# Cross-attention and a routed expert layer: an earlier plan, list blanks filled slot by slot, the mask by matmul, entry weights from raw exponentials

## The chip, the cores and the metric

The kernel runs on one core of a Trainium2 chip, written in Bass: each engine has its own instruction stream and every wait on a semaphore is written out. The metric is the device time of one execution in microseconds.

## What is computed

`x` is 16 batches of 112 tokens of 512 numbers, `ctx` 16 batches of 375 rows. Each token is normalised, attends to the rows of its batch that the mask allows, and the readout is added to it. Then a layer of 64 experts (512 to 2 x 192 to 512) is added, eight experts a token, with weights from a softmax; an expert that is only a second choice is replaced by the most similar first choice.

```python
scores = jnp.einsum('bsd,bmd->bsm', hidden_states, memory_tokens) * scale
scores = jnp.where(memory_mask[:, None, :], scores, neg_inf)
...
top_val, top_idx = lax.top_k(probs, TOP_K)
top_val = top_val / jnp.clip(top_val.sum(-1, keepdims=True), 1e-12)
...
replace = secondary_mask & ~primary_mask & (best_sim >= THRESH)
mapping = jnp.where(replace, best_primary, jnp.arange(E))
...
hact = jax.nn.silu(gate) * up
```

## The kernel before, in words

**First phase** (`phase1`, L363): slots n = -3 to 20, and in each slot every engine works on several batches at different lags (`batches`, L369). In slot s SyncE loads x of batch s+3, its mask, ctxT of s+2 and ctx of s+1, and stores batches s-2 and s-3. TensorE, in the order of L1191, turns the probabilities of s-1, multiplies the scores of s, reads out s-1, spreads s-4, turns the normalised rows of s-2 and s+1, multiplies the router logits of s-2 and the places of s-3. VectorE (`slot`, L815) runs place_entries of s-4, top of s-3, the norm of s+1 and the second norm of s-2 by turns, one instruction of each chain at a time (`taking_turns`, L355); then score of s, resid of s-1 and publish of s-4. Every link of a chain waits for the one before it (`Chain`, L320).

**score** (L703) scales the scores out of PSUM and adds a mask tile that ACT makes from a loaded mask broadcast over 112 rows (`mask_add`, L994), then takes the maximum; ACT's `exp_scores` (L1012) reads the sum from SBUF.

**top** (L738) finds the eight best experts of each token (keys in `key8`), copies the first four into `key4`, behind which four sentinels stand, and marks both sets with match_replace. **place_entries** (L758) normalises the exponentials, sums them over the chosen experts, inverts the sum, turns a token's places in the lists into eight entries and picks their weights by comparing and summing over 8 x 64. **spread** (L1167) distributes entries over 128 partitions, **publish** (L782) writes them into slot8 and token, and GpSimd's **enter** (L606) scatters them into `list_table` in DRAM by seven indirect DMAs a batch. The lists are filled with blanks beforehand: SyncE's `fill` in slot 1 (L446: zero rows, then five blocks of 128 blanks for all experts, two DMAs a block), the other ten blocks in slots 2 to 7.

**The plan** runs after all slots: four matmuls of totals (L1196), the chains replaceable, ranks and remap on VectorE (L893), a product with the permutation (L1203), the row of experts in the order of their sizes (`static_rows`, L864). On it (`PLAN_STATIC`, L480) SyncE waits before it loads any weights: w1 of units 0 and 1, w2 of unit 0; then it waits for all entries (`tabled`, L518), loads four lists, and after them w1 of unit 2 and w2 of unit 1.

**Second phase**: 63 experts as units of two or three tiles of up to 128 tokens, the largest first, then overflow units. GpSimd gathers a unit's tokens through its list, TensorE turns them, ACT and VectorE split tokens and weights into high and low parts (`w1_low`, L936; `x_low`, L927), gate_up needs all low parts of its unit (L1232), and results are scattered back with an add.

## Time and profile before

| | us |
|---|---|
| median of 3 runs | 859.49 (858.67 to 861.8) |
| the profiled execution, its own time | 857.27 |
| its span, first to last instruction | 855.5 |
| TensorE busy | 688.9 (81%) |
| VectorE busy | 570.2 (67%) |
| GpSimd busy | 515.6 (60%) |
| ScalarE busy | 459.7 (54%) |

The mean granted TensorE clock is 0.907 of full speed. The profile's busy shares are averages over phases that have different limits, so what a change in one phase is worth has to be read from that phase.

### The profile page before, as it was taken

What the parts mean: (1) busy time and instruction counts of PE and PEld (TensorE: products, weight loads), DVE (VectorE), ACT (ScalarE), POOL (GpSimd) and SP (SyncE); (2) the same over time, 40 slices, a digit from 0 to 9 for tenths busy, and PEclk for the clock granted to TensorE, in tenths of its full rate; (3) what the DMA queues carried; (4) which work ended last, traced back from release to release, by engine and by line L of the source; (5) the groups of instructions that cost most, each with busy time, mean ns of one, the idle gap of its engine ahead of it and who ended that gap; (6) DMA issues with size and microseconds to landing.
All of it is one profiled execution on the core that took longest, in us unless ns stands there. A gap on an engine that the chain in (4) does not pass through costs nothing. (4 is left out here: it accounts for less than half of the span.)

```text
span 855.5 us, 15366 instructions
## 1 busy us (share of the span) xinstructions
PE 688.9 (81%) x4262; PEld 564.0 (66%) x4262; DVE 570.2 (67%) x1371; ACT 459.7 (54%) x900; POOL 515.6 (60%) x461
## 2 busy tenths in 40 slices
PE   4767779973118999999999898999989898998750
PEld 2434445542107999988888888887878788787630
DVE  3676998976316777666776777777776776776720
ACT  3524444431005666677767676767667676666620
POOL 5024666676634578788776666666666666666440
PEclk9987997875557999999999999999999999999965
DMA  8999994651066799999999999999999999999557
GB/s 258 305 317 304 315 363 156 210 197 38 6 195 196 165 245 248 240 233 246 234 249 266 244 271 248 256 238 250 250 246 239 242 237 249 228 232 255 122 105 162
DMA packets 111302, 193.77 MB, mean 227 GB/s; under 512 B 35722, under 2 KB 37642, under 8 KB 109809
## 3 DMA queue, kind: packets, MB, share of 16 engines
q1 hardware_dynamic: 78018, 129.43, 49.6%
q0 software_dynamic: 33200, 63.37, 36.0%
q8 instruction: 35, 0.57, 0.3%
q14 instruction: 49, 0.40, 0.1%
HBM read 144.06 MB, written 59.38 MB: 238 GB/s over the span
## 5 line engine op out<-in xcount | busy, mean ns | idle before, releaser
L1241 PE MATMUL bank<-xh,w1h 128*128 128x256 f32 (+7 forms) x768 | 228.3, 297 | 20.6 <-DVE h L916 10.9
L1243 PE MATMUL bank<-xh,w1l 128*128 128x256 f32 (+7 forms) x768 | 219.5, 286 | 0.0
L1242 PE MATMUL bank<-xl,w1h 128*128 128x256 f32 (+7 forms) x768 | 219.4, 286 | 0.0
L630 POOL DMA_INDIRECT xg<-normed_tokens,list x145 | 158.3, 1092 | 64.7 <-issue 48.7
L614 POOL DMA_INDIRECT list_table<-token,slot x112 | 113.4, 1012 | 106.7 <-DVE token L789 73.7
L1241 PEld LDWEIGHTS bank<-xh,w1h 128*128 128x128 f32 x768 | 146.4, 191 | 26.3 <-issue 26.1
L639 POOL DMA_INDIRECT out_rows<-ys,list x73 | 115.8, 1586 | 72.5 <-ACT ys L1065 55.3
L639 POOL DMA_INDIRECT second_sum<-ys,list x70 | 112.3, 1604 | 66.8 <-ACT ys L1065 42.8
L1242 PEld LDWEIGHTS bank<-xl,w1h 128*128 128x128 f32 x768 | 146.9, 191 | 0.0
L1243 PEld LDWEIGHTS bank<-xh,w1l 128*128 128x128 f32 x768 | 146.6, 191 | 0.0
L933 DVE TENSOR_TENSOR xl<-bank,xh 128x448 fp32r<-128x448 f32 (+3 forms) x145 | 84.2, 617 | 90.1 <-ACT xh L1072 53.3
L939 DVE TENSOR_TENSOR w1l<-raw,w1h 128x1536 fp32r<-128x1536 f32 x65 | 114.4, 1761 | 37.1 <-ACT w1h L1077 30.4
L1055 ACT CAST hh<-h 128x512 fp32r<-128x512 f32 (+6 forms) x64 | 39.0, 610 | 151.7 <-DVE h L916 80.7
L1077 ACT CAST w1h<-raw 128x1536 fp32r<-128x1536 f32 x65 | 97.5, 1499 | 32.7 <-DMA raw<-in_w 32.7
L1223 PE MATMUL bank<-ident,xg 112*128 112x112 f32 (+3 forms) x580 | 77.1, 268 | 32.9 <-DMA xg<-normed_tokens,list 22.2
L1223 PEld LDWEIGHTS bank<-ident,xg 112*128 112x128 f32 (+3 forms) x580 | 63.3, 144 | 52.2 <-issue 23.1
L1065 ACT ACTIVATE ys<-bank,list 112x512 f32<-112x512 f32 (+3 forms) x143 | 89.3, 680 | 2.9 <-PE bank L1259 2.9
L1072 ACT CAST xh<-bank 128x448 fp32r<-128x448 f32 (+3 forms) x145 | 70.8, 537 | 23.1 <-issue 16.0
L924 DVE TENSOR_TENSOR hl<-h,hh 128x512 fp32r<-128x512 f32 (+6 forms) x64 | 43.6, 681 | 46.9 <-issue 32.8
L1136 PE MATMUL bank<-ctxT_s,xnT 128*112 128x375 f32 x128 | 56.0, 592 | 12.0 <-DMA ctxT_s<-in_ctxT 10.8
L1254 PE MATMUL bank<-w2h,hh 128*112 128x512 f32 (+3 forms) x144 | 57.6, 400 | 5.5 <-DVE hl L924 5.5
L1256 PE MATMUL bank<-w2h,hl 128*112 128x512 f32 (+3 forms) x144 | 57.4, 399 | 0.0
(211 smaller groups left out, 1146.4 us busy)
## 6 DMA issues: line engine op xcount, KB each, us to landing
raw<-in_w SPq DMA_DIRECT2D x195, 256.0 KB
raw<-in_w2a SPq DMA_DIRECT2D x65, 256.0 KB
ctxT_s<-in_ctxT SPq DMA_DIRECT2D x16, 768.0 KB
ctx_s<-in_ctx SPq DMA_DIRECT2D x16, 768.0 KB
raw<-in_w2b SPq DMA_DIRECT2D x65, 128.0 KB
list_table<-blank SPq DMA_DIRECT2D x30, 256.0 KB
second_sum<-zeros SPq DMA_DIRECT2D x18, 256.0 KB
x_in<-in_x SPq DMA_DIRECT2D x16, 224.0 KB
```

The costliest lines, as they stand in the source:

```text
L614: pool.indirect_dma_start(table, bass.IndirectOffsetOnAxis(ap=slot8[b.four][:, k:k + 1], axis=0), token[b.four][:, k, :], None).then_inc(t ...
L630: pool.indirect_dma_start(xg[u.on(XGS)][0:u.m, t, :], None, normed, bass.IndirectOffsetOnAxis(ap=lists[u.on(LISTS)][0:u.m, t, 0:1], axis=0 ...
L639: pool.indirect_dma_start((out, second)[u.sums()], bass.IndirectOffsetOnAxis(ap=lists[u.on(LISTS)][0:u.m, t, 0:1], axis=0), ys[u.on(2)][0: ...
L933: v.tensor_tensor(xl[u.on(2)][:, :, part], turned(u, t), xh[u.on(2)][:, :, part].bitcast(F32), ALU.subtract).then_inc(xl_s, 1)
L939: v.tensor_tensor(w1l[u.on(2)][:].rearrange("p c f -> p (c f)"), raw1[u.on(RAW1)][:], w1h[u.on(2)][:].rearrange("p c f -> p (c f)").bitcas ...
L1065: a.activation(ys[u.on(2)][0:u.m, t, :], y_bank(u, t)[0:u.m, :], ACT.Copy, scale=of_row).then_inc(ys_s, 1)
L1072: a.copy(xh[u.on(2)][:, :, t * u.m:(t + 1) * u.m], turned(u, t)).then_inc(xh_s, 1)
L1077: a.copy(w1h[u.on(2)][:].rearrange("p c f -> p (c f)"), raw1[u.on(RAW1)][:]).then_inc(w1h_s, 1)
L1223: mm = pe.transpose(turned(u, t)[:, c, :], xg[u.on(XGS)][0:u.m, t, c * P:(c + 1) * P], ident[0:u.m, 0:u.m])
L1241: pe.matmul(bank[m][:, 0:W], wh, mh, start=(c == 0), stop=False)
L1242: pe.matmul(bank[m][:, 0:W], wh, ml, start=False, stop=False)
L1243: mm = pe.matmul(bank[m][:, 0:W], wl, mh, start=False, stop=(c == DK - 1))
```

## The change

- **Early plan.** The four matmuls of totals are issued in slot 18 on TensorE, behind places and ahead of spread, and spread moves to the end of every slot. In slot 19 VectorE runs place_entries of batch 15 by turns with replaceable, ranks and remap.
- **Staged blanks.** Two fills (one block) in each of slots 0 to 14, in five groups with a semaphore each; enter waits for group i at batches 0, 3, 6, 10 and 13. The rows of padding in out, normed and second_sum are dropped, and with them their zero fills; the overflow scatter has a bounds check in their place.
- **The mask.** One load of 16 x 375 bytes, one conversion on ACT to 0 or -1e30 in bf16, and for each batch a bf16 matmul of 16 rows that writes the batch's mask into the score bank before the scores are added. The scale goes into ACT's copy of xnT. The maximum and the exponential read PSUM; scores of the next batch wait for the exponential.
- **Weights.** Entry weights are picked from raw exponentials, summed over the eight entries, and divided by that sum, clipped at 1e-12 of the whole.
- **Sentinels.** They stand in front of the eight keys in one tile, so that the copy into `key4` goes.
- **Order.** w1 of unit 2 and w2 of unit 1 are loaded ahead of the wait for the entries and of the lists; unit 0's w1_low is ahead of its x_low.

```diff
+GROUPS = 5
...
-NEAR = 640
...
-ROWS = TOK + PADS
...
-        mask_s = [sb1(f"mask_s{i}", [T, M], U8) for i in range(MASKS)]
+        mask_s = sb1("mask_s", [B, M], U8); masked = sb1("masked", [B, M], BF16); of_batch = sb1("of_batch", [B, B, T], BF16)
...
-        madd = two1("madd", [T, M])
...
-        sc = two1("scores", [T, M])
...
-        key8 = sb1("key8", [T, TOPK])
-        key4 = sb1("key4", [T, TOPK])
+        key8 = sb1("key8", [T, NSENT + TOPK])
...
-        einv = sb1("einv", [T, 1]); pm = sb1("pm", [T, E]); s8 = sb1("s8", [T, 1])
-        s8c = sb1("s8c", [T, 1]); s8i = sb1("s8i", [T, 1])
+        s8 = sb1("s8", [T, 1]); s8c = sb1("s8c", [T, 1]); s8i = sb1("s8i", [T, 1])
...
-            FILL_AT, FAR_AT = 1, range(2, 8)
...
-            def load_mask(b):
-                wait(sp, madd_s, b.n - MASKS + 1)
-                sp.dma_start(mask_s[b.on(MASKS)][:], mask[b.n:b.n + 1].broadcast_to([T, M])).then_inc(mask_in[b.on(MASKS)], 16)
...
-            def fill_lists(i, done):
+            def fill_lists(i):
...
+                done = filled[i // (FILLED // BLANKS // GROUPS)]
...
-            def fill(b):
...
-                sp.wait_ge(const_pool, 2)
-                for i in range(PADS // P):
-                    sp.dma_start(out[TOK + i * P:TOK + (i + 1) * P, :], zeros[:, 0:D]).then_inc(filled, 16)
-                    sp.dma_start(normed[TOK + i * P:TOK + (i + 1) * P, :], zeros[:]).then_inc(filled, 16)
-                sp.wait_ge(const_pool, 2 + PADS // BLANKS)
-                for i in range(NEAR // BLANKS):
-                    fill_lists(i, filled)
-                sp.dma_start(table[PAD_LIST:PAD_LIST + BLANKS].rearrange("(o n) c -> o (n c)", o=1),
-                             blank[0:1].rearrange("o n c -> o (n c)")).then_inc(filled, 16)
...
-                    for i in range(CLEAR_AT.index(s.n) * ROWS // P // len(CLEAR_AT), (CLEAR_AT.index(s.n) + 1) * ROWS // P // len(CLEAR_AT)):
+                    for i in range(CLEAR_AT.index(s.n) * TOK // P // len(CLEAR_AT), (CLEAR_AT.index(s.n) + 1) * TOK // P // len(CLEAR_AT)):
...
-                batches(s, (-3, load_x), (-3, load_mask), (-2, load_ctxT), (-1, load_ctx))
+                batches(s, (-3, load_x), (-2, load_ctxT), (-1, load_ctx))
...
-                if s.n == FILL_AT:
-                    fill(s)
-                if s.n in FAR_AT:
-                    far = (FILLED - NEAR) // BLANKS
-                    for i in range(far * FAR_AT.index(s.n) // len(FAR_AT), far * (FAR_AT.index(s.n) + 1) // len(FAR_AT)):
-                        fill_lists(NEAR // BLANKS + i, far_filled)
+                if s.n == 0:
+                    sp.wait_ge(const_pool, 2 + PADS // BLANKS)
+                    sp.dma_start(table[PAD_LIST:PAD_LIST + BLANKS].rearrange("(o n) c -> o (n c)", o=1),
+                                 blank[0:1].rearrange("o n c -> o (n c)")).then_inc(filled[0], 16)
+                if 0 <= s.n < FILLED // BLANKS:
+                    fill_lists(s.n)
...
+            sp.dma_start(mask_s[:], mask[:]).then_inc(mask_in, 16)
...
+            load_w1(Unit(2))
+            load_w2(Unit(1))
...
-            load_w1(Unit(2))
-            load_w2(Unit(1))
...
-                nc.gpsimd.memset(key4[:, SELK + i:SELK + i + 1], float(i + 1)).then_inc(const_pool, 1)
+                nc.gpsimd.memset(key8[:, i:i + 1], float(i + 1)).then_inc(const_pool, 1)
...
-                if b.n == 0:
-                    pool.wait_ge(filled, FILLS * 16)
-                if b.n == NEAR // T:
-                    pool.wait_ge(far_filled, (FILLED - NEAR) // BLANKS * 2 * 16)
+                for i in range(GROUPS):
+                    if b.n == i * (FILLED // GROUPS) // T:
+                        pool.wait_ge(filled[i], ((FILLED // BLANKS // GROUPS) * 2 + (i == 0)) * 16)
...
-                                        ys[u.on(2)][0:u.m, 0, :], None, compute_op=ALU.add).then_inc(scattered[u.sums()], 16)
+                                        ys[u.on(2)][0:u.m, 0, :], None, compute_op=ALU.add, bounds_check=TOK - 1, oob_is_err=False
+                                        ).then_inc(scattered[u.sums()], 16)
...
-                dve.wait_ge(madd_s, b.n + 1)
...
-                yield from ch.link(v.scalar_tensor_tensor(sc[b.par][:], bank[1][0:T, 0:M], SCALE, madd[b.par][:], ALU.mult, ALU.add))
-                yield from ch.link(v.tensor_reduce(nmax[b.par][:], sc[b.par][:], AX, ALU.max, negate=True), tell=True)
+                yield from ch.link(v.tensor_reduce(nmax[b.par][:], bank[1][0:T, 0:M], AX, ALU.max, negate=True), tell=True)
...
-                yield from ch.link(v.max(key8[:], k[:, 0:E]))
...
-                yield from ch.link(v.tensor_copy(key4[:, 0:SELK], key8[:, 0:SELK]))
-                yield from ch.link(v.match_replace(rest[:, 1, 0:E], key8[:], k[:, 0:E], 5.0))
-                yield from ch.link(v.match_replace(rest[:, 0, :], key4[:], k[:], 5.0))
+                yield from ch.link(v.max(key8[:, NSENT:], k[:, 0:E]))
...
+                yield from ch.link(v.match_replace(rest[:, 1, 0:E], key8[:, NSENT:], k[:, 0:E], 5.0))
+                yield from ch.link(v.match_replace(rest[:, 0, :], key8[:, 0:TOPK], k[:], 5.0))
...
-                yield from ch.link(v.reciprocal(einv[:], esum[b.par][:]))
-                yield from ch.link(v.scalar_tensor_tensor(pm[:], eall[b.par][:], einv[:], mk[b.par][:, 1, :], ALU.mult, ALU.mult))
-                yield from ch.link(v.tensor_reduce(s8[:], pm[:], AX, ALU.add))
-                yield from ch.link(v.tensor_scalar(s8c[:], s8[:], 1e-12, None, ALU.max))
-                yield from ch.link(v.reciprocal(s8i[:], s8c[:]))
...
-                yield from ch.link(v.tensor_tensor(of_entry[:], of_entry[:], pm[:].unsqueeze(1).to_broadcast(wide), ALU.mult))
+                yield from ch.link(v.tensor_tensor(of_entry[:], of_entry[:], eall[b.par][:].unsqueeze(1).to_broadcast(wide), ALU.mult))
...
+                yield from ch.link(v.tensor_reduce(s8[:], w8[:], AX, ALU.add))
+                yield from ch.link(v.scalar_tensor_tensor(s8c[:], esum[b.par][:], 1e-12, s8[:], ALU.mult, ALU.max))
+                yield from ch.link(v.reciprocal(s8i[:], s8c[:]))
...
-            def slot(s):
-                Chain.start_again(dve)
-                taking_turns(s, (4, place_entries), (3, top), (-1, norm_and_scale), (2, renormed_x))
-                taking_turns(s, (0, score))
-                if s.n == 0:
-                    constants()
-                taking_turns(s, (1, resid))
-                taking_turns(s, (4, publish))
...
-            phase1(dve, slot)
...
-            dve.wait_ge(plan_ps, 1)
-            turns(replaceable(), ranks(), remap())
+            def slot(s):
+                Chain.start_again(dve)
+                if s.n == TOTALS_AT + 1:
+                    dve.wait_ge(plan_ps, 1)
+                    turns(place_entries(s - 4), replaceable(), ranks(), remap())
+                else:
+                    taking_turns(s, (4, place_entries), (3, top), (-1, norm_and_scale), (2, renormed_x))
+                taking_turns(s, (0, score))
+                if s.n == 0:
+                    constants()
+                taking_turns(s, (1, resid))
+                taking_turns(s, (4, publish))
...
+            dve.wait_ge(const_pool, 1)
+            v.tensor_copy(of_batch[:], ident[0:B, 0:B].unsqueeze(2).to_broadcast([B, B, T])).then_inc(of_batch_s, 1)
+            phase1(dve, slot)
...
+            w1_low(Unit(0))
...
-            w1_low(Unit(0))
...
-            def mask_add(b):
...
-                act.wait_ge(mask_in[b.on(MASKS)], (b.nth(MASKS) + 1) * 16)
-                wait(act, c_score, (b.n - 1) * SCORE)
-                a.activation(madd[b.par][:], mask_s[b.on(MASKS)][:], ACT.Copy, scale=NEG, bias=-NEG).then_inc(madd_s, 1)
...
-                a.activation(pr[b.par][:, 0:M], sc[b.par][:], ACT.Exp, bias=nmax[b.par][:],
+                a.activation(pr[b.par][:, 0:M], bank[1][0:T, 0:M], ACT.Exp, bias=nmax[b.par][:],
...
-                a.copy(xnT[b.par][:], bank[0][:, 0:DK * T].rearrange("p (c t) -> p c t", c=DK)).then_inc(xnT_sb, 1)
+                a.activation(xnT[b.par][:], bank[0][:, 0:DK * T].rearrange("p (c t) -> p c t", c=DK), ACT.Copy, scale=SCALE).then_inc(xnT_sb, 1)
...
+            act.wait_ge(mask_in, 16)
+            a.activation(masked[:], mask_s[:], ACT.Copy, scale=NEG, bias=-NEG).then_inc(masked_s, 1)
...
-                                          (-1, mask_add), (1, rough(rough_c, c_resid, RESID, rstd_c))))
+                                          (1, rough(rough_c, c_resid, RESID, rstd_c))))
...
-                wait(pe, c_score, b.n * SCORE)
+                wait(pe, probs_sb, b.n)
+                if b.n == 0:
+                    pe.wait_ge(masked_s, 1)
+                    pe.wait_ge(of_batch_s, 1)
+                pe.matmul(bank[1][0:T, 0:M], of_batch[:, b.n, :], masked[:], start=True, stop=False)
...
-                                   start=(c == 0), stop=(c == DK - 1))
+                                   start=False, stop=(c == DK - 1))
...
+            def totals():
...
+                pe.wait_ge(c_top, B * TOP)
+                pe.matmul(bank[0][0:E, 0:E], ones_b[0:T, 0:E], run[0][:, 0, :], start=True, stop=True)
+                pe.matmul(bank[0][0:E, 64:80], run[0][:, 0, :], ones_b[0:T, 0:16], start=True, stop=True)
+                pe.matmul(bank[0][0:E, 80:96], run[0][:, 1, :], ones_b[0:T, 0:16], start=True, stop=True)
+                pe.matmul(bank[0][0:E, 128:192], ones_b[0:T, 0:E], run[0][:, 1, :], start=True, stop=True).then_inc(plan_ps, 1)
...
-                stages(s)
...
-            stages = (lambda s: batches(s, (1, turn_probs), (0, scores), (1, readout), (4, spread), (2, turn_xn2),
-                                         (-1, turn_xn), (2, logits), (3, places)))
+                batches(s, (1, turn_probs), (0, scores), (1, readout), (2, turn_xn2), (-1, turn_xn), (2, logits), (3, places))
+                if s.n == TOTALS_AT:
+                    totals()
+                batches(s, (4, spread))
...
-            pe.wait_ge(c_top, B * TOP)
-            pe.matmul(bank[0][0:E, 0:E], ones_b[0:T, 0:E], run[0][:, 0, :], start=True, stop=True)
-            pe.matmul(bank[0][0:E, 64:80], run[0][:, 0, :], ones_b[0:T, 0:16], start=True, stop=True)
-            pe.matmul(bank[0][0:E, 80:96], run[0][:, 1, :], ones_b[0:T, 0:16], start=True, stop=True)
-            pe.matmul(bank[0][0:E, 128:192], ones_b[0:T, 0:E], run[0][:, 1, :], start=True, stop=True).then_inc(plan_ps, 1)
...
-FILLS = 2 * PADS // P + NEAR // BLANKS * 2 + 1
...
+TOTALS_AT = B + 2
...
```

## Rows read from the trace of the kernel before

**Rows 1.** The page, costliest groups: VectorE's subtraction for w1l.

```profile
L939 DVE TENSOR_TENSOR w1l<-raw,w1h 128x1536 fp32r<-128x1536 f32 x65 | 114.4, 1761 | 37.1 <-ACT w1h L1077 30.4
```

**Rows 2.** Windows: stretch, length, PE PEld DVE ACT POOL busy (instructions), clock, DMA, GB/s.

```profile
57.00:197.00 140.00, 113.62 (x470) 67.23 (x468) 116.74 (x530) 55.69 (x160) 85.99 (x84) 0.84 0.77 252
197.00:262.00 65.00, 15.36 (x70) 11.01 (x69) 25.60 (x112) 7.08 (x13) 37.99 (x39) 0.51 0.32 92
262.00:855.00 593.00, 524.03 (x3584) 465.13 (x3584) 395.27 (x591) 373.97 (x669) 378.94 (x282) 0.97 0.94 229
...
150.00:160.00 10.00, 8.28 (x43) 5.01 (x42) 9.26 (x43) 4.97 (x14) 6.70 (x7) 1.00 0.57 177
160.00:170.00 10.00, 10.00 (x35) 6.24 (x33) 9.32 (x45) 5.09 (x14) 6.39 (x8) 0.66 0.73 260
```

**Rows 3.** Timeline of VectorE: start, us, instruction, [idle before, releaser].

```profile
38.80 0.16 DVE L762 RECIPROCAL einv<-esum 112x1 f32<-112x1 f32 x1
...
43.29 0.69 DVE L681 BATCH_NORM_STATS2 st_a<-x_in 112x6 f32<-112x512 f32 x1 [4.18 <-DMA x_in<-in_x]
...
57.22 0.17 DVE L762 RECIPROCAL einv<-esum 112x1 f32<-112x1 f32 x1
...
152.02 0.17 DVE L762 RECIPROCAL einv<-esum 112x1 f32<-112x1 f32 x1
...
162.85 0.17 DVE L762 RECIPROCAL einv<-esum 112x1 f32<-112x1 f32 x1
...
196.70 0.16 DVE L762 RECIPROCAL einv<-esum 112x1 f32<-112x1 f32 x1
...
223.19 0.17 DVE L787 TENSOR_SCALAR slot<-bank 128x7 int32<-128x7 f32 x1 [1.12 <-PE bank L1174]
...
235.93 0.28 DVE L865 CAST prow<-bank 1x128 int32<-1x128 f32 x1 [2.21 <-PE bank L1205]
```

**Rows 4.** Groups of VectorE, 150 to 171 us: busy us, mean ns, idle.

```profile
L710 DVE SCALAR_TENSOR_TENSOR scores<-bank,madd 112x375 f32<-112x375 f32 x2 | 1.1, 548 | 0.0
L711 DVE TENSOR_REDUCE nmax<-scores 112x1 f32<-112x375 f32 x2 | 1.1, 544 | 0.1
...
L763 DVE SCALAR_TENSOR_TENSOR pm<-eall,einv,mk 112x64 f32<-112x64 f32 x2 | 0.6, 278 | 0.0
...
L764 DVE TENSOR_REDUCE s<-pm 112x1 f32<-112x64 f32 x2 | 0.4, 209 | 0.0
...
L748 DVE COPY key<-key 112x4 f32<-112x4 f32 x2 | 0.3, 159 | 0.0
```

**Rows 5.** Timeline of TensorE, four stretches.

```profile
31.58 2.69 PE L1136 MATMUL bank<-ctxT_s,xnT 128*112 128x375 f32 x8
...
141.96 4.94 PE L1136 MATMUL bank<-ctxT_s,xnT 128*112 128x375 f32 x8
...
202.18 0.61 PE L1173 MATMUL bank<-entry,ident 112*128 112x14 f32 x2 [5.06 <-DVE last L779]
...
262.37 0.69 PE L1241 MATMUL bank<-xh,w1h 128*128 128x384 f32 x1 [0.49 <-issue]
```

**Rows 6.** Timeline of GpSimd, the last entries of the lists.

```profile
216.53 0.99 POOL L614 DMA_INDIRECT list_table<-token,slot  x1 [1.81 <-issue]
...
233.19 0.97 POOL L614 DMA_INDIRECT list_table<-token,slot  x1 [0.30 <-issue]
```

**Rows 7.** Timeline of SyncE's queue after the plan.

```profile
237.22 3.67 SPq L506 DMA_DIRECT2D raw<-in_w  x6
...
243.64 4.22 SPq L499 DMA_DIRECT2D list<-list_table  x4
```

**Rows 8.** DMA view, 0 to 130 us: all packets, one group of issues.

```profile
DMA packets 14391, 40.34 MB, mean 310 GB/s; under 512 B 4274, under 2 KB 5073, under 8 KB 13419
...
ctxT_s<-in_ctxT SPq DMA_DIRECT2D x14, 768.0 KB
```

**Rows 9.** Waits, 0 to 230 us: total us, times, longest.

```profile
ACT probsT L981 <- remote: 11.9, 2, 7.2
```

More of the change, by code:

```diff
@@ L73 @@
 W1_PART = DK * 2 * F // W1_PARTS
-XS, CTXS, MASKS, STORED = 6, 3, 4, 3
+XS, CTXS, STORED = 6, 3, 3
 assert STATIC == E - 1
@@ L148, in program @@
     table = nc.dram_tensor("list_table", (PAD_LIST + BLANKS, LINE), I32, kind="Internal").ap()
-    second = nc.dram_tensor("second_sum", (ROWS, D), F32, kind="Internal").ap()
-    normed = nc.dram_tensor("normed_tokens", (ROWS, D), F32, kind="Internal").ap()
+    second = nc.dram_tensor("second_sum", (TOK, D), F32, kind="Internal").ap()
+    normed = nc.dram_tensor("normed_tokens", (TOK, D), F32, kind="Internal").ap()
     with ExitStack() as stack:
@@ L284, in program @@
         const_pool = sem("const_pool"); const_dve = sem("const_dve"); const_in = sem("const_in")
-        filled = sem("filled"); far_filled = sem("far_filled")
+        filled = sems("filled", GROUPS)
         x_in = sems("x_in", XS); ctxT_in = sems("ctxT_in", CTXS); ctx_in = sems("ctx_in", CTXS)
-        mask_in = sems("mask_in", MASKS)
+        mask_in = sem("mask_in"); masked_s = sem("masked_s"); of_batch_s = sem("of_batch_s")
         x1_out = sems("x1_out", STORED); xn2_out = sems("xn2_out", STORED)
-        c_norm = sem("c_norm"); c_normed = sem("c_normed"); c_renorm = sem("c_renorm"); xn_s = sem("xn_s"); xn2_s = sem("xn2_s"); madd_s = sem("madd_s"); c_score = sem("c_score"); c_resid = sem("c_resid")
+        c_norm = sem("c_norm"); c_normed = sem("c_normed"); c_renorm = sem("c_renorm"); xn_s = sem("xn_s"); xn2_s = sem("xn2_s"); c_score = sem("c_score"); c_resid = sem("c_resid")
         c_top = sem("c_top"); c_place = sem("c_place"); c_slots = sem("c_slots")
@@ L622, in _ @@
                 pool.wait_ge(x1_out[i], stores * 16)
-            pool.wait_ge(cleared_sum, ROWS // P * 16)
+            pool.wait_ge(cleared_sum, TOK // P * 16)
             pool.wait_ge(c_plan, PLAN_STATIC)
@@ L1312 @@
     args = [nc.dram_tensor(k, a.shape, mybir.dt.from_np(a.dtype), kind="ExternalInput").ap() for k, a in data.items()]
-    args.append(nc.dram_tensor("out_rows", (ROWS, D), F32, kind="ExternalOutput").ap())
+    args.append(nc.dram_tensor("out_rows", (TOK, D), F32, kind="ExternalOutput").ap())
     program(nc, *args)
```

## The prediction

> **What bounds the kernel now.** I began with the windows by stage. The run has three stages. From 262 us to the end TensorE is busy 524.0 of 593 us at a granted clock of 0.97 [rows 2]: the experts' matmuls, which the change leaves alone, so whatever moves their first matmul moves the end by the same amount. That first matmul starts at 262.37 us [rows 5]. From 197 to 262 us everything is thin, TensorE busy 15.4 of 65 us at 0.51 [rows 2]: the tail of the list building, the plan, the first weights and lists. From 57 to 197 us VectorE is busy 116.7 of 140 us and TensorE 113.6 at 0.84 [rows 2]: attention and routing, one batch a slot. So the change is worth what it takes out of the first 262 us.
>
> Next the timeline of VectorE gives the slots. Each begins with the reciprocal of L762. Slot 4 runs from 38.80 to 57.22, 18.4 us, with a wait of 4.18 us for x in it [rows 3]; the twelve slots 5 to 16 take 57.22 to 196.70, 11.62 us each; the quiet one from 152.02 takes 10.83 us [rows 3], nearly all of it VectorE's own work. After slot 16 come three short slots; the last publish is at 223.19 and the static plan row at 235.93 [rows 3].
>
> GpSimd writes a batch's entries into the lists with seven indirect DMAs: thirteen steps between 216.53 and 233.19 [rows 6] make 1.28 us a step, 8.97 us a batch. It ends at 234.16 (233.19 and 0.97), 37.5 us after the end of slot 16. SyncE starts the weights at 237.22 only, when the plan row is there, and the lists at 243.64 [rows 7], 46.9 us after slot 16; the first expert matmul follows 18.7 us after the lists.
>
> **Step 1, the start.** The staged blanks take the burst of list fills (with eight zero fills of 256 KB, dropped altogether) out of slots 1 to 7 and put two fills into each of slots 0 to 14. SyncE is then not held before the loads of x and ctxT, so the wait of 4.18 us in slot 4 should go, and slot 4 is counted as an ordinary slot below. The sixteen mask loads become one small load; constants and loads are issued earlier by some us. The one-time copy of the batch selector stands on VectorE ahead of the first x, which it otherwise waits for: nothing, at worst 2 us. The mask matmul is not in the trace. A pass over 375 columns of f32 costs 2.69/8 = 0.34 us at full clock (0.62 at the lower one [rows 5]); below it is nothing. I take 0.3 in each slot, nearest to that row. It counts only in slots 1 to 3, where TensorE has no waits. Slot 4 begins at 37.0 us, between 35 and 40.
>
> **Step 2, the slot.** Taken off VectorE: the score add 0.55, the copy 0.16, pm 0.28, its sum 0.21 and three one-column instructions priced as the copy, 0.48 [rows 4]: 1.68 us. Put back at the end of the chain: an eight-column sum (0.21) and two one-column instructions (0.32), 0.53 us, in full, since the chain is alone there and each waits for the one before. Net 1.15. The bounds are 1.68 (the additions fill waits) and 0.3 (the removed ones ran interleaved, so at half price, 0.84 less 0.53). The maximum now reads PSUM: the row that reads it (L710, 548 ns) and the row that reads SBUF (L711, 544 ns) are alike [rows 4], so nothing. The Trainium skill, VectorE: DVE Perf Modes, section "The TRN2 errata", charges a PSUM source 62 cycles more than an SBUF one, an estimate of 0.06 us a slot; by it the sum below would be 0.8 us later, and the two rows do not bear it out.
>
> So the quiet slot of 10.83 becomes 9.7 (9.15 to 10.5). The mean slot has 0.79 us of stall on top (11.62 less 10.83): one ACT copy alone waits 7.2 us for nothing that the profile names [rows 9]. With the burst spread I keep half: 10.1 us. DMA does not forbid it: by 130 us 40.34 MB had moved at 310 GB/s, fourteen of the sixteen ctxT loads of 768 KB among them [rows 8], while VectorE was in slot 11, and 2.1 MB of zeros go. The rest, five loads of that size (two ctxT, three ctx) and the last stores, is some 6 MB, 20 us: everything can be in by 145 us. GpSimd's 8.97 us a batch lies below too. TensorE is the close one: 113.6/12 = 9.5 us a slot at a clock of 0.84, with the mask matmul 9.8. Below that a faster VectorE buys nothing.
>
> The order on TensorE changes with it: spread goes behind the transposes, logits and places. Those no longer wait for place_entries, but publish, behind spread, now waits for them, and place_entries begins with the product that needs places, whose wait stood five instructions later. At full clock both are in time; at the lower clock they come a us late. That is in the half stall that I keep. The wait of scores for probs_sb costs nothing: turn_probs, ahead of it, waits for the same. ACT loses the mask and gains nothing.
>
> Slots 4 to 16: 13 x 10.1 = 131.3, so slot 16 ends at 168.3 instead of 196.70.
>
> **Step 3, the tail and the plan.** From there to the last publish it took 27 us. The 5.06 us for which TensorE stood ahead of spread [rows 5] held back batch 15's logits: 3 us go, and 1 us of links. The plan's twenty instructions now take turns with place_entries of batch 15, ahead of its publish: at most 0.21 each [rows 4], 4.2, some in the chain's own waits; I add 3. The totals on TensorE stand ahead of batch 14's spread and wait for batch 15's top, which ends before batch 14's place_entries does: nothing, and VectorE finds them done a slot later. The last publish is 26 us after slot 16 (23 to 33; the upper end adds what the plan took alone, most of 12.7 us). GpSimd needs 4 x 8.97 = 35.9 us for the last four batches, so a publish before 26.9 is hidden.
>
> **Step 4, weights, then lists.** The plan row follows the last publish by some 2 us, so SyncE starts weights 28.5 us after slot 16, under GpSimd's last batch. But the loads of unit 2 and w2 of unit 1 now stand ahead of the lists: thirteen issues. Eight took 237.22 to 243.64, 0.8 each [rows 7]; thirteen take 10.4, to 38.9. The entries have landed by about 38 (2 us after GpSimd's end; between 0 and the 9.5 that the rows allow). Lists at 39 instead of 46.9.
>
> **Step 5, to the first matmul.** w1_low (1.76 us [rows 1]) moves ahead of x_low: it ran last before. The weights of unit 2 no longer travel with the first gathers: bounds 0 and 4.5 us, I take 2.5, the middle, as the same bytes still follow closely. 18.7 becomes 14.5 (12.5 to 18.7).
>
> **Sum.** 168.3 + 39 + 14.5 = 221.8 for the first expert matmul, instead of 262.4: 40.6 us less. The profiled execution took 857.27 us (span 855.5 and 1.8 around it), so 816.7; the median of the runs is 2.2 above it: 819.
>
> **The rivals.** *TensorE becomes the bound of the slot.* At 160 to 170 us it is busy 10.00 of 10 us at a clock of 0.66, at 150 to 160 us 8.28 at 1.00 [rows 2]: with the mask matmul the first is a slot of 11.2 us, 13 of them 145.6, the end 14.3 later: 833. For it: TensorE's 9.8 lies just beside VectorE's 9.7. Against it: a TensorE that never waits keeps its clock up. Chance 0.24.
>
> *The plan holds the last publish.* Most of its 12.7 us comes along: last publish at 33, weights to 46, lists at 46: 7 us later, 826. Chance 0.12.
>
> *The slots do not move* because something other than VectorE sets them (DMA latency, the unnamed stalls): 11.6 each, slot 4 with them. 38.8 + 13 x 11.6 = 189.6; gain 7.1 from slot 4 and 12.1 from steps 4 and 5: 840. Chance 0.05.
>
> *Better than that*: no stall, 13 x 9.7 from 36: slot 16 ends at 162.1, gain 46.8 against mine of 40.6: 813. The floor is GpSimd: publish of batch 0 at 45, sixteen times 8.97, then 3 and 14.5: 206, or 803. Chance 0.15.
>
> *Slower: TensorE's clock stays down.* The eight score matmuls take 2.69 us at 2.4 GHz and 4.94 where the lower level mixes in [rows 5], and between 197 and 262 us, with waits between all groups, the clock is at 0.51, the 1.2 GHz level [rows 2]. TensorE's slot is 9.5 x 0.84 = 8 us at full clock, 16.5 with the mask at 1.2 GHz: 37 + 214 = 251.5, first matmul at 305, 902. It decides where slot 16 ends after 262.4 - 53.5 = 208.9: from 13.2 us a slot, a mean clock under 8.3/13.2 = 0.63 in this stage. The Trainium skill, TensorE: Matmul & The Clock Gate, section "HAM oscillation", says that waits between groups of matmuls bring the lower clock back for each next group, which speaks against an order with a new wait in it. The trace agrees for the thin stage; where it is 0.84 it bears out only a part of the rule. Chance 0.04.
>
> **How the numbers follow.** My forecast has 0.40. The likeliest time is 819. The range goes from the floor, 803, up to 840, which takes in TensorE as the bound and the held publish; outside lie the slower case and half of the unmoved one, with some room for sums of bad ends: 2 in 10. A difference of 0.5% (4.3 us) is about what a measurement of this kernel can tell from none. Faster by more 0.95, same 0.01, slower 0.04.
>
> **What would show it.** Right: VectorE's slots near 10 us from slot 4 on, no wait for x in slot 4; batch 15's place_entries with the plan's instructions between; weights issued before GpSimd's last list entry; w1l before the first xl; first expert matmul near 222 us; from there to the end 593 us as before. Wrong: slots at 11 us with TensorE fully busy (the first rival); a last publish more than 27 us after slot 16, with GpSimd waiting for it (the second); or a stage of experts that is not 593 us long, which no term of mine holds.

## The result and the profile after

The changed kernel takes 845.8 us (842.8 to 847.6) beside 863.1 us of the kernel before on the same chip: a ratio of 0.980 (0.977 to 0.982). It is faster by some 17 us, not by 41. The profiled execution took 843.9 us. Its windows, with the columns of [rows 2]:

```profile
20.00:57.00 37.00, 35.64 (x165) 21.04 (x164) 29.62 (x133) 19.80 (x54) 5.74 (x6) 1.00 1.01 364
57.00:197.00 140.00, 109.06 (x453) 63.63 (x451) 104.75 (x482) 50.73 (x142) 88.68 (x88) 0.85 0.64 210
197.00:262.00 65.00, 22.45 (x110) 18.89 (x111) 23.73 (x77) 10.98 (x16) 35.85 (x35) 0.57 0.42 122
262.00:842.00 580.00, 511.75 (x3524) 454.28 (x3524) 386.90 (x579) 366.61 (x659) 374.51 (x277) 0.97 0.95 230
```

From 57 to 197 us the clock is what it was, TensorE, VectorE and ScalarE are less busy than before, and only GpSimd is a little busier (88.7 us, before 86.0). None of them is at a limit, so somebody waits. The timeline of VectorE shows where. L763 is publish, L743 the first instruction of the next slot, L829 the static plan row, L919 the first w1l:

```profile
39.55 0.23 DVE L743 TENSOR_TENSOR placed<-bank,mk 112x64 f32<-112x64 f32 x1 [0.49 <-PE bank L1144]
...
48.19 0.17 DVE L763 TENSOR_SCALAR slot<-bank 128x7 int32<-128x7 f32 x1 [0.21 <-PE bank L1154]
...
48.80 0.23 DVE L743 TENSOR_TENSOR placed<-bank,mk 112x64 f32<-112x64 f32 x1
...
137.14 0.15 DVE L706 TENSOR_SCALAR rstd_c_var<-mv_c 112x1 f32<-112x1 f32 x1
139.06 0.17 DVE L763 TENSOR_SCALAR slot<-bank 128x7 int32<-128x7 f32 x1 [1.77 <-remote]
...
184.48 0.23 DVE L743 TENSOR_TENSOR placed<-bank,mk 112x64 f32<-112x64 f32 x1
...
208.32 0.17 DVE L763 TENSOR_SCALAR slot<-bank 128x7 int32<-128x7 f32 x1 [1.19 <-PE bank L1154]
...
209.08 0.28 DVE L829 CAST prow<-bank 1x128 int32<-1x128 f32 x1
...
220.59 0.15 DVE L849 TENSOR_SCALAR prow<-bank 1x1 int32<-1x1 f32 x1 [8.11 <-remote]
...
221.60 1.74 DVE L919 TENSOR_TENSOR w1l<-raw,w1h 128x1536 fp32r<-128x1536 f32 x1
```

Slot 4, which ends before GpSimd's first scatter, takes 9.25 us (39.55 to 48.80). Slots 5 to 16 take 48.80 to 184.48, 11.31 us each (before 11.62). The mean hides that an ordinary slot did not become shorter: from publish to publish the median of the twelve is 11.17 us, before 10.87. The mean fell because the kernel before had one slot of 16.79 us and two of 12.8 and 13.2.

Ahead of publish VectorE stands still. "Remote" means that no instruction that moves the semaphore ended shortly before it moved. VectorE's waits, in us, times and longest: 33 us ahead of publish, and one in the plan:

```profile
DVE slot L763 <- remote: 24.2, 11, 3.1
DVE slot L763 <- PE bank L1154: 9.1, 5, 3.8
DVE prow L849 <- remote: 8.1, 1, 8.1
```

TensorE had been done. Its timeline at that place, then GpSimd's:

```profile
136.00 0.22 PE L1144 MATMUL bank<-run,minus 112*112 112x64 bf16 x1
...
136.27 0.37 PE L1154 MATMUL bank<-last,spread_to 112*128 112x14 f32 x2
136.49 0.58 PE L1097 MATMUL bank<-ident,probs 112*128 112x112 f32 x3
...
137.50 2.82 PE L1116 MATMUL bank<-ctxT_s,xnT 128*112 128x375 f32 x4
...
248.75 0.67 PE L1224 MATMUL bank<-xh,w1h 128*128 128x384 f32 x1
```

```profile
128.83 0.97 POOL L594 DMA_INDIRECT list_table<-token,slot  x1 [2.46 <-DVE token L765]
...
136.95 0.97 POOL L594 DMA_INDIRECT list_table<-token,slot  x1 [0.30 <-issue]
139.92 0.96 POOL L594 DMA_INDIRECT list_table<-token,slot  x1 [2.00 <-DVE token L765]
...
220.92 0.96 POOL L594 DMA_INDIRECT list_table<-token,slot  x1 [0.30 <-issue]
235.48 1.07 POOL L610 DMA_INDIRECT xg<-normed_tokens,list  x1 [13.60 <-DMA list<-list_table]
```

Spread (L1154) ends at 136.64; publish starts at 139.06. Besides spread it waits only for the scatters of four batches before, and those ended at 104.02. TensorE meanwhile works on. The trace also records when each semaphore moved, that is, when the update that an instruction makes at its end arrived. For the scatters that run from 128.83 to 137.92 us, worked out from those records:

```
update of       matmul ends   semaphore moves   later by
readout           131.37          131.38          0.01
turned xn         135.02          135.03          0.01
logits            135.83          136.10          0.27
places            136.21          138.98          2.77
spread            136.64          139.04          2.40
turned probs      137.08          139.09          2.01
```

The other slots look alike. For the scatters of batches 0 to 11, the last updates of the slot come 1.08 to 1.63 us after the end of GpSimd's last scatter, in one burst; that of the logits is sometimes let through sooner, up to 1.81 us ahead of that end, but late too. Updates of VectorE and ScalarE are never late by more than 0.07 us, nor are TensorE's in slot 4, before GpSimd has begun. So a slot is 0.85 us from publish to the first scatter, 9.09 for the seven, 1.14 to the burst: 11.08 from 127.98 to 139.06.

SyncE's queue has the second loss:

```profile
211.30 14.24 SPq L487 DMA_DIRECT2D raw<-in_w  x6
226.31 0.34 SPq L493 DMA_DIRECT2D raw<-in_w2a  x1
...
228.13 1.38 SPq L487 DMA_DIRECT2D raw<-in_w  x3
...
232.21 6.45 SPq L480 DMA_DIRECT2D list<-list_table  x6
```

The six w1 issues take 14.24 us, where they took 3.67 [rows 7]. From 212.7 to 224.7 us the instructions of SyncE's sequencer, register moves too, begin 0.70 to 0.73 us apart, or twice that; afterwards a register move is followed within 0.1 us. GpSimd's last scatter ends at 221.88.

### The profile page after: what moved, and what is told of

The parts are those of the page before. It is cut to its first block and busy times, and to the rows that moved or that the text cites. A ratio compares the mean times of both kernels' runs of the same rounds, so it can differ in the third digit from the quotient of the medians.

```text
span 842.1 us, 15268 instructions
## 1 busy us (share of the span) xinstructions
PE 688.6 (82%) x4278; PEld 563.3 (67%) x4278; DVE 556.1 (66%) x1308; ACT 454.7 (54%) x885; POOL 518.2 (62%) x461
## 5 line engine op out<-in xcount | busy, mean ns | idle before, releaser
L919 DVE TENSOR_TENSOR w1l<-raw,w1h 128x1536 fp32r<-128x1536 f32 x65 | 114.4, 1760 | 36.9 <-ACT w1h L1053 30.8
L1048 ACT CAST xh<-bank 128x448 fp32r<-128x448 f32 (+3 forms) x145 | 70.6, 536 | 33.3 <-PE bank L1206 26.9
L904 DVE TENSOR_TENSOR hl<-h,hh 128x512 fp32r<-128x512 f32 (+6 forms) x64 | 43.6, 682 | 46.9 <-issue 31.3
L1238 PE MATMUL bank<-w2l,hh 128*112 128x512 f32 (+3 forms) x144 | 57.3, 398 | 0.0
```

What stands on the lines that cost most here:

```text
L919: v.tensor_tensor(w1l[u.on(2)][:].rearrange("p c f -> p (c f)"), raw1[u.on(RAW1)][:], w1h[u.on(2)][:].rearrange("p c f -> p (c f)").bitcas ...
L1048: a.copy(xh[u.on(2)][:, :, t * u.m:(t + 1) * u.m], turned(u, t)).then_inc(xh_s, 1)
```

## Experiments

Publish to publish, slot 4 to slot 16, is called the slot; times are medians beside the kernel before on the same chip. before_five, more_updates, stores_behind, the two idle_matmuls and fewer_matmuls were executed once each, under the profiler, so their slots are read rather than their times.

**Is it the order on TensorE, or GpSimd?** Spread back at its old place:

```diff
-(1, readout), (2, turn_xn2), (-1, turn_xn), (2, logits), (3, places)) ... (4, spread)
+(1, readout), (4, spread), (2, turn_xn2), (-1, turn_xn), (2, logits), (3, places))
```

> The changed kernel with spread at its old place in TensorE's order (behind readout, ahead of turn_xn2); everything else as changed. In the changed kernel publish (L763) starts every 11.31 us from slot 4 to slot 16. Theory A (held updates): TensorE's semaphore updates at the end of a slot reach their waiters only about 1.1 us after the last of GpSimd's seven scatters of the batch before, so a slot is 0.85 + 9.07 + 1.2 = 11.1 us whatever the order of TensorE; moving spread frees publish but leaves place_entries waiting for the update of places, and the slot stays at 10.7 to 11.4 us, the time within 4 us of the changed kernel's. Theory B (order): publish waits because spread stands last; then the wait of publish goes, the slot falls to 9.7 to 10.2 us, and the time falls by 12 to 17 us.

The slot became 11.68 us, the time 856.0 (847.2 to 860.9), ratio 0.9998 (0.996 to 1.004): the gain was gone. The profiled execution is the fastest of the ten, 847.2 us, and shows only a part of that loss: its first expert matmul comes at 252.89, 4.1 us later than in the changed kernel. The wait of publish went, mostly to place_entries, as theory A said, and to the residual, which waits for readout (L1125):

```profile
DVE x L703 <- PE bank L1125: 13.4, 9, 2.7
DVE placed L743 <- remote: 12.8, 3, 5.1
DVE placed L743 <- PE bank L1144: 9.9, 9, 2.4
```

B falls; A underrated what the new place is worth. Then GpSimd's part alone, with five of a batch's seven scatters; the entries of the other two columns stay out of the lists:

```diff
-for k in range(ENTERS):
+for k in range(ENTERED):              # 5, also in the waits for the landings
     pool.indirect_dma_start(table, ... slot8[b.four][:, k:k + 1] ...
```

> The changed kernel with five of the seven scatters of a batch; the entries of the other two columns stay out of the lists, so part of the tokens' experts is left out. Theory A (held updates): GpSimd's batch falls from 9.07 to 6.5 us, the updates come through that much sooner, and the slot falls until VectorE's own work ends it: publish every 9.3 to 10.0 us instead of 11.31, no wait of over 0.5 us ahead of publish, slot 16 ends at about 183.9 - 12 x 1.6 = 165, time 20 to 27 us under the changed kernel's (the last two batches' tail shortens too). Theory B (order): TensorE's order is untouched, so publish stays at 11.1 to 11.4 us and only the tail behind slot 16 shortens, by 4 x 2.5 = 10 us at most.

Slot 9.27 us, 808.3 us, ratio 0.942 (0.935 to 0.949); slot 16's publish at 160.39. The experts' stage is no shorter for the missing entries (594.6 us from the first expert matmul to the end), so what was gained was gained ahead of it. All "remote" waits of publish are gone:

```profile
DVE slot L763 <- PE bank L1154: 7.5, 6, 3.3
...
58.00:160.00 102.00, 94.54 (x434) 56.66 (x432) 94.99 (x438) 46.15 (x133) 56.96 (x55) 0.95 0.84 280
```

The slot is now that of slot 4 in the changed kernel, 9.25 us, which had no scatters beside it. The granted clock is higher too, 0.95 in this stage where the changed kernel has 0.85; what that adds to the shorter slot is not separated. The same taken from the kernel before:

> The kernel before with five of the seven scatters of a batch (the other entries stay out of the lists). With GpSimd out of the way a slot is VectorE's own: VectorE is busy 116.7 of 140 us over slots of 11.62, 9.7 us a slot, against 8.6 us a slot in five_scatters (95.0 of 102 us, slots of 9.27). If the change's smaller VectorE work is worth what it measures, publish comes every 10.2 to 10.6 us from slot 4 to slot 16, 1.0 to 1.3 over five_scatters. If the gain of the slots came from elsewhere (order on TensorE, staged blanks), it is at 9.3 to 9.7 us as well, or at 11 us and more.

Slot 10.55 us, as expected: with GpSimd out of the way the change is worth 1.28 us a slot.

```profile
60.00:170.00 110.00, 93.74 (x406) 57.21 (x404) 100.19 (x450) 49.50 (x141) 52.28 (x53) 0.91 0.85 286
```

**Can the hold be shifted to where it does no harm?** The scatters begin later:

```diff
 split_wait(pool, c_slots, (b.n + 1) * SLOTS)
+if b.n + 6 < B:                      # start_5_*: if b.n + 2 < B:
+    pool.wait_ge(c_norm, (b.n + 7) * NORM)   #   c_top, (b.n + 3) * TOP
```

> The changed kernel; GpSimd's scatters of a batch wait besides publish for VectorE's norm statistics of the slot behind it (c_norm, batches 0 to 9), an event some 2.4 us after publish. Nothing is left out, and GpSimd does the same work in the same 9.07 us. Theory A (an update of TensorE that falls due while the last two scatters of a batch run is held until about 1.1 us after them): the last two scatters now run from about 9.5 to 12 us after publish, while logits, places, spread and the turned probabilities fall due 7.9 to 9.1 us after it, so most of them pass, and publish comes every 9.3 to 10.4 us instead of 11.31; the time falls by 8 to 20 us. Theory G (GpSimd's length itself sets the slot, as a stage that must end before the next publish): a later start makes the slot longer by what it is later, 12.5 to 13.5 us, and the time rises by over 10 us.

> As start_2_later, with the wait on the end of top of the slot behind (c_top, batches 0 to 13), some 4.9 us after publish. Theory A: the last two scatters run from 11.8 to 14.3 us after publish, that is 2 to 5 us into the next slot, where only readout and the turned xn2 fall due and both have slack; publish every 9.2 to 9.7 us, slot 16 ends at 159 to 165 instead of 183.86, GpSimd then runs without a break until 200 to 208 instead of 221.9, and the time falls by 14 to 22 us. Theory G: slots of 15 to 16 us and a longer time.

> start_5_later with the order of lists_sooner (first w1, the lists behind the scatters, then the other weights). Theories A and C together: the two gains add, 14 to 22 us and the 8 to 10 us that lists_sooner showed, for 814 to 824 us. If GpSimd's last batches are what ends both, the gains overlap and it is within 3 us of start_5_later's time less 8.

All are slower than the changed kernel: 861.5 us with slots of 12.79 (ratio 1.006, 1.002 to 1.010), 875.6 with slots of 13.96 (1.017, 1.009 to 1.025), and 871.8 with slots of 13.95 (1.016, 1.011 to 1.021). That is theory G's side, though start_5_later stays under G's 15 to 16 us, and A's first form, that only updates in the time of the last two scatters are held, falls. The traces say how. A hold now begins sooner in a run of scatters, for updates due 4.0 to 5.9 us after its start in batches 0 to 9 of start_2_later, and still lasts until near its end or past it. In the two start_5 kernels a batch that starts late is also followed by the next without a pause: fourteen scatters run together, and updates are held by up to 11 us.

**What uses up the room in a run?** First the number of updates. More of them on matmuls that are there anyway, fewer where spread's update tells the same, and, for the traffic beside the scatters, later stores (the loads queued behind them on SyncE move too):

```diff
 for c in range(DK):                                   # more_updates
     mm = pe.matmul(bank[1][0:T, 0:M], ...)
+    mm.then_inc(spare if c < DK - 1 else score_ps, 1)
-mm.then_inc(place_ps, 1)                              # fewer_updates, beside lists_sooner
+if b.n < 1:
+    mm.then_inc(place_ps, 1)
 sp.wait_ge(c_resid, b.n * RESID + 1)                  # stores_behind
+if b.n > 2:
+    sp.wait_ge(tabled[(b.n - 3) % 4], ((b.n - 3) // 4 + 1) * ENTERS * 16)
```

> The changed kernel; the mask's matmul, the first three of scores and the first two of readout each increment a semaphore that nobody waits for, six updates more of TensorE in a slot. No work is added. Theory Q (while GpSimd scatters without a break only about four updates of TensorE come through, later ones wait for its pause): readout's extra updates take the places, the turned xn2 and xn become the fifth and later, so logits can only follow after the pause; publish comes every 12.5 to 14.5 us instead of 11.31. Theory A in its first form (only the time counts: updates due during the last two scatters of a batch) and any theory in which updates are free: publish every 11.2 to 11.5 us.

> lists_sooner with two updates of TensorE fewer in a slot: those of logits and places are dropped where that of spread, which TensorE makes behind them in the same slot, tells the same (kept for the first two and the first batch); their waits look at spread's. Theory Q: four of the six left pass, spread is the fifth instead of the seventh and is released earlier in some slots, so publish comes every 10.4 to 11.1 us (lists_sooner: 11.18) and the time falls by 1 to 9 us below lists_sooner's; it can't reach the 9.27 of five_scatters, since GpSimd then no longer pauses. Theories in which only time counts: spread is held as before, 11.1 to 11.3 us, the time within 1 us of lists_sooner's.

> The changed kernel; SyncE's two stores of a slot (x1 to the output, the normed tokens) wait besides for the landing of GpSimd's scatters of the batch of that slot, so that they run in its pause and beside the first scatters of the next batch, not beside the last two. Theory S (it is the stores' traffic beside the scatters that holds TensorE's updates: in the changed kernel SyncE issues them within 0.4 us of the first update held, and slots 17 to 19, without any SyncE traffic, show updates passing in the midst of 21 scatters): updates due at the end of a slot are no longer held, publish comes every 9.4 to 10.4 us. Theory P (GpSimd's scatters alone hold them, whatever else moves): publish every 11.0 to 11.5 us, holds until 1.1 to 1.6 us after the last scatter as before.

Slots of 11.24, 11.15 (lists_sooner, from which it differs: 11.18) and 11.18 us; fewer_updates took 834.7 us, about what lists_sooner does (835.9). Q falls on both sides, and S falls. Then TensorE's instructions, more of them without use, or fewer, with chunks of scores, logits and readout left out:

```diff
+for i in range(20):                                   # or 6
+    pe.matmul(bank[3][0:T, 0:64], tri[:], tri[:, 0:64], start=True, stop=True)
 for c in range(MK):                                   # fewer_matmuls: range(1), scores and logits range(2)
     mm = pe.matmul(bank[3][0:T, :], pT[b.par][:, c, :], ...)
```

> The changed kernel with twenty bf16 matmuls of 64 columns more in a slot, ahead of readout in its own bank and overwritten by it: about 40 instructions of TensorE more beside the 80 it has, 1 to 2 us of its idle time, nothing for the other engines. Theory N (while GpSimd scatters without a break, TensorE gets some 45 to 50 instructions through before its updates are held; the traces of the changed kernel show every update pass up to the 43rd and nearly every one held from the 49th): the turned xn2 is then held already, logits can only follow behind the pause, and publish comes every 12.5 to 14.5 us instead of 11.31. Any theory by time alone: TensorE's end of the slot moves by 1 to 2 us at most, into the hold, and publish stays at 11.1 to 11.6 us.

> The same with six matmuls, about 12 instructions more. Theory N: the turned xn, now at the 33rd to 43rd instruction, falls among the held ones, logits and the rest as before; publish every 11.2 to 11.9 us. Theory by time: 11.1 to 11.4 us and the turned xn passes.

> The changed kernel with scores and logits over two of their four chunks and readout over one of its three: about 24 of 80 instructions of TensorE fewer in a slot; the other chunks are left out of scores, logits and residual, so tokens go to other experts (the experts' stage is not compared). Theory N: logits, places and spread fall below the 49th instruction and pass, only the turned probabilities are held; publish comes every 9.5 to 10.6 us. Theory by time alone: TensorE's work is 3 to 4 us shorter, yet VectorE's order sets when spread can start, so it falls due where it did and is held until GpSimd pauses: publish every 11.0 to 11.5 us.

Twenty gave 13.01 us and 867.8 us, on N's side. Now readout is held, and the residual waits for it:

```profile
DVE x L703 <- remote: 31.0, 8, 5.1
DVE slot L763 <- PE bank L1156: 16.4, 13, 3.7
```

The hold also begins sooner: the turned xn2 is held when due 4.6 and 5.6 us after a run's start, where the changed kernel lets it pass at 6.2. Six gave 11.52 on the mean, inside N's range and 0.1 us above the other's, but through one slot of 14.3; it decides little. Fewer gave 11.57 on the mean, against N, but in slots of 8.1 to 15.7: updates pass, publish comes early, GpSimd's next batch follows without a pause, and the next slot pays. So a busier TensorE brings the hold forward and GpSimd's pauses end it. A slot can't be shorter for long than a batch and its pause.

The same traces set time against count. Counted from a run's start, in matmuls and weight loads as the trace has them, the first held update stands as follows:

| runs of scatters | us after the start | TensorE's instructions |
|---|---|---|
| changed kernel, thirteen runs of seven | 6.2 to 8.2 | 37 to 58 |
| start_5_later, seven runs | 1.9 to 4.9 | 35 to 55 |
| changed kernel, the run of 21 | 19.3 | 61 |

In that last run an update passed at 16.1 us, behind 49 instructions. The time differs tenfold and the count less than twofold, which speaks for the count. It is not sharp (59 to 69 in idle_matmuls_20, once 100), some records are missing, and no run varied the count with the times left as they were, so this is argued and not shown.

**The lists.** The order of SyncE's issues:

```diff
 load_w1(Unit(0))
-load_w1(Unit(1)); load_w2(Unit(0)); load_w1(Unit(2)); load_w2(Unit(1))
 for i in range(4):
     sp.wait_ge(tabled[i], B // 4 * ENTERS * 16)
 for n in range(4):
     load_list(Unit(n))
+load_w1(Unit(1)); load_w2(Unit(0)); load_w1(Unit(2)); load_w2(Unit(1))
```

> The changed kernel with the first four lists issued right behind the first w1 and the wait for GpSimd's scatters, and the other ten weight transfers behind the lists. Theory C (SyncE is slowed while GpSimd scatters: 14.2 us for six issues, 0.7 us for each instruction of its sequencer): nothing stands ahead of the lists when the scatters end at 221.9, so the first list is issued at 223 to 225 instead of 232.2, the first expert matmul comes at 240 to 242 instead of 248.75, and the time falls by 6 to 8 us. Theory D (the weights are the need): the transfers now behind the lists come too late for units 0 and 1, the first matmuls of unit 0 or 1 wait for them, and the time falls by under 2 us.

> The changed kernel with the old order of SyncE's issues: w1 of unit 2 and w2 of unit 1 behind the lists again, eight issues ahead of them instead of thirteen. Theory C: the first list moves from 232.2 to 227.5 to 228.5 and the time falls by 3 to 5 us, so that this part of the change costs. Theory D: units 1 and 2 wait for their weights and the time is within 1 us or longer.

lists_sooner: first list at 222.95, first expert matmul at 241.17, 835.9 us, ratio 0.975 (0.968 to 0.983). order_before (eight issues ahead): list at 227.17, matmul at 244.50, 838.6 us, 0.977 (0.970 to 0.984). C holds.

```profile
209.64 5.60 SPq L487 DMA_DIRECT2D raw<-in_w  x3
222.95 3.38 SPq L480 DMA_DIRECT2D list<-list_table  x4
227.11 1.42 SPq L487 DMA_DIRECT2D raw<-in_w  x3
```

**The plan.** The totals and the plan's three chains behind slot 19 again:

```diff
-if s.n == TOTALS_AT: totals()          # TensorE's slot
+totals()                               # behind phase1
-turns(place_entries(s - 4), replaceable(), ranks(), remap())
+turns(replaceable(), ranks(), remap()) # VectorE, behind phase1
```

> The changed kernel with the plan behind the slots again: the totals on TensorE and the plan's three chains on VectorE come after slot 19, as in the kernel before. Theory C (whatever SyncE and TensorE finish while GpSimd still scatters is slowed or held until it ends): the plan's rows come at 220 to 226 instead of 209.4, the thirteen weight issues then go at full speed, the first list is issued at 232 to 237 instead of 232.2, and the time rises by 0 to 4 us, so the early plan bought next to nothing. Theory F (the early plan is worth what it moves): the weights start 9 to 12 us later and everything behind them too, and the time rises by 8 us or more.

> plan_late and lists_sooner together: the plan behind the slots as before, the lists right behind the scatters, ten of the thirteen weight issues behind them. If the early plan is worth nothing because GpSimd's scatters end the stage anyway, the first list is issued at 222.5 to 224, the first expert matmul comes at 240 to 242.5, and the time is within 2 us of lists_again's. If the early plan is worth the first weights that it lets through (w1 of unit 0 is issued at 209.6 in lists_sooner and would be at 216 to 218), the first matmul waits for w1l and the time is 3 to 8 us above lists_again's.

> The changed kernel itself on the chip of this call, to compare with: 842 to 848 us, first list at 231 to 233.

> lists_sooner on the chip of this call. Theory C (the weights ahead of the lists cost what SyncE is slowed by): 6 to 10 us under changed_again. If the difference between the calls was the chip's: within 2 us of it.

plan_late: weights at 216.06 instead of 211.30, first list at 232.06 instead of 232.21, 844.2 us, 0.984 (0.980 to 0.989): the early plan bought nothing there. On one chip: changed_again 843.0, lists_again 835.3, plan_late_lists 837.4 us. So the order of issues is worth 7.8 us, and the early plan, with that order, 2.1 by the medians, which their ranges do not tell from nothing (834.8 to 838.5 and 836.2 to 838.1). lists_sooner is faster than both kernels.

## Why the prediction was wrong

In ends of slots, lists and first expert matmul, us:

| step | before | forecast | measured | missed |
|---|---|---|---|---|
| slot 4 ends | 57.22 | 47.1 | 48.80 | 1.7 |
| slots 5 to 16 | 139.5 | 121.2 | 135.7 | 14.5 |
| slot 16 to the lists | 46.9 | 39 | 47.7 | 8.7 |
| lists to first matmul | 18.7 | 14.5 | 16.5 | 2.0 |
| first expert matmul | 262.4 | 221.8 | 248.75 | 26.9 |

*Step 1* was right in its mechanism, and 1.7 us off by two misses that partly cancel: slot 4 began at 39.55 instead of 37.0 and took 9.25 us instead of 10.1. The wait for x in slot 4 is gone, and from 20 to 57 us DMA moves 364 GB/s with TensorE busy 35.6 of 37 us. It is 8.4 of the 13.6 us by which the first matmul comes sooner.

*Step 2* was right on VectorE and wrong on the slot. Its work shrank as worked out (net 1.15; 1.28 between before_five and five_scatters), its floor was even lower than 9.7 (9.27), and the maximum from PSUM costs nothing:

```profile
L690 DVE TENSOR_REDUCE nmax<-bank 112x1 f32<-112x375 f32 x3 | 1.6, 535 | 0.0
```

535 ns beside 544 to 548 in [rows 4]: this trace, too, does not bear out the charge that the Trainium skill, VectorE: DVE Perf Modes, "The TRN2 errata", puts on a PSUM source. The step that failed is the sentence "GpSimd's 8.97 us a batch lies below too", with the half of the unnamed stall that was to go. GpSimd's batch is a floor of 9.1 us and a pause of about 2, through TensorE's updates, though no wait in the program ties publish to the scatters of the batch before. The sign stood in [rows 9]: the ScalarE copy that waited 7.2 us for nothing named had its update held, with fourteen scatters in one run, and it was put down as a burst of DMAs. before_five shows the kernel before losing 1.1 us a slot to the same (11.62 to 10.55); of the 12.9 us in all, 6.2 lie in the one slot of that copy, 16.79 us long beside 10.59. In the changed kernel no slot is that long, but nearly every one has its part of the hold.

Of the new order it was said that "publish, behind spread, now waits for them", at a cost; spread_back shows the reverse: without the new place the gain is gone.

*Step 3* was right: the last publish comes 23.8 us after slot 16 (26 forecast), the plan's chains run between place_entries' links without a stall. GpSimd ends 37.4 us after slot 16 (35.9 forecast). But what the early plan was for, an early start of the weights, is worth 0 to 2 us.

*Step 4* failed at "thirteen take 10.4": that price was read from a stretch in which GpSimd was idle, and the issues were moved beside its scatters, where six took 14.24. order_before and lists_sooner bring the first expert matmul 4.3 and 7.6 us forward.

*Step 5*: w1l (221.60 to 223.34) does run before the first xl and the mechanism holds; the gain was mis-sized, 2.2 us instead of 4.2. In order_before, where the weights of unit 2 are behind the lists again, the stretch from the lists to the first matmul is 17.3 instead of 16.5 us, so their competition is 0.8, not 2.5. From the first expert matmul to the end it is 593.4 us (before 593.1), as forecast.

*The rivals.* TensorE did not become the bound (109.1 of 140 us). The plan did not hold the last publish. The clock stayed at 0.85 in this stage: the rule on waits between groups of matmuls that spoke for the slower case (the Trainium skill, TensorE: Matmul & The Clock Gate, "HAM oscillation") did not decide here, although TensorE's waits grew (30.9 of the 140 us idle, before 26.4). The argument set against TensorE as the bound, that a TensorE that never waits keeps its clock up, is not what [rows 2] show: from 160 to 170 us it was busy 10.00 of 10 us at 0.66. What came closest is the rival given 0.05: the slots hardly move because "unnamed stalls" set them. That its 840 us lies 6 us from the measured time is in part luck: it ends slot 16 at 189.6, 5.1 us late, and counts 10.7 us of steps 4 and 5 that did not come.

## What to carry to other kernels

A stall that the profile leaves unnamed is not noise to be halved: look at what every other engine does while it lasts and when it ends. Before an engine is counted as lying below the bound, ask whether others could be held while it runs; taking a part of its work away, as five_scatters does, answers that in one run. A price read beside an idle engine is not the price beside a busy one, so issues that are moved must be priced where they land. And a mean over slots hides which of them changed.

## What the runs showed of the hardware

While GpSimd issues indirect DMAs one behind the other, TensorE's semaphore updates come late, though its matmuls go on. In the changed kernel's runs of seven scatters (9 us) they pass at first; those due from 6.2 to 8.2 us on are held, the last of a slot until 1.08 to 1.63 us after the run. In start_5_later the hold begins at 1.9 to 4.9 us and reached 11 us in a run of fourteen. With little work on TensorE updates pass in the midst of 21 scatters (at 200.61 and 208.24 us in the changed kernel), yet its last plan products, done at 213.97, were told at 220.49, while scatters still ran: a hold does not always wait for the pause. SyncE's sequencer begins an instruction every 0.7 us or slower from 212.7 to 224.7 us, up to 2.8 us behind that run; VectorE's and ScalarE's updates are on time (0.07 us at most). It is not the profiler's doing: without it the changed kernel takes 845.8 us and five_scatters 806.7 to 808.5. Which path TensorE, SyncE and GpSimd share stays open; neither the number of updates nor the stores beside the scatters decides it.
